# Attention in twelve slots of two heads instead of twenty-four slots of one

### Which function is being tuned?

```python
q, k, v = heads(h_ @ Wq.T + bq), heads(h_ @ Wk.T + bk), heads(h_ @ Wv.T + bv)
content   = einsum('bhqd,bhkd->bhqk', q + bias_u, k)           # 374 x 374 for each head
pos_score = rel_shift(einsum('bhqd,hpd->bhqp', q + bias_v, p)) # 374 x 511, then shifted
attn = softmax((content + pos_score) * scale)
out  = x + einsum('bhqk,bhkd->bhqd', attn, v) @ Wo.T + bo
```

### What was edited?

A slot now holds both heads of a pair for one query tile, and a batch has 12 slots. Each stage is done for the two heads one after the other over its two banks, and the semaphores count pairs. The transposes of a slot's probabilities are made in the same slot, one slot earlier than before in terms of units, and each side job has a place before (0) or behind (1) them. The positions of the next batch are spread over slots 2 to 11 and the first two of its own attention; their copies go out as two heads of one query tile at a time. The scatter on GpSimd is cut in three parts instead of two.

```diff
 def side_jobs(att, prev, nxt):
     if att:
-        jobs += [(2, "sk", 2), (5, "squ", 2), (8, "sk", 3), (11, "squ", 3)]
+        jobs += [(1, 1, "sk", 2), (2, 1, "squ", 2), (3, 1, "sk", 3), (5, 0, "squ", 3)]
     if prev:
-        jobs += [(2, "rt", 0), (4, "rb", 0), (6, "rb", 1), (7, "wo", 0), (10, "x2t", 0), (12, "gate", 0), (16, "count", 0)]
+        jobs += [(2, 0, "rt", 0), (3, 0, "rb", 0), (4, 0, "rb", 1), (5, 1, "wo", 0), (6, 1, "x2t", 0), (7, 0, "gate", 0),
+                 (9, 0, "count", 0)]
     if nxt:
-        jobs += [(0, "q", 0), (1, "k", 0), (3, "sqv", 0), (9, "sqv", 1), (13, "sqv", 2), (14, "v", 0), (15, "sk", 0),
-                 (17, "squ", 0), (18, "sqv", 3), (19, "sk", 1), (21, "squ", 1)]
+        jobs += [(0, 0, "q", 0), (0, 1, "k", 0), (1, 0, "sqv", 0), (4, 1, "sqv", 1), (7, 1, "sqv", 2), (8, 0, "sk", 0),
+                 (8, 1, "sk", 1), (9, 1, "squ", 0), (10, 0, "squ", 1), (10, 1, "sqv", 3), (11, 0, "v", 0)]
...
+            def content(b, n, where):
+                quad, t, e, pair = duo(n + 1)
+                wait(pe, scored, UNITS * b + 2 * n + 2)
...
+                for i in range(2):
+                    ins = mm(bank[i][:, 0:T], qu_stack[64 * i:64 * i + 64, pair, t * P:(t + 1) * P],
+                             k_stack[64 * i:64 * i + 64, pair, 0:T], start=True, stop=True)
+                ins.then_inc(content_ps, 1)
+            def positions(b, r):
+                pair, t = r // NT, r % NT
+                wait(pe, pos_sb, UNITS * b + 2 * r)
+                for i in range(2):
+                    ins = mm(bank[2 + i][:, :], qv_stack[64 * i:64 * i + 64, pair, t * P:(t + 1) * P],
+                             p_stack[64 * i:64 * i + 64, pair, :], start=True, stop=True)
+                ins.then_inc(pos_ps, 1)
+            def probs_transposes(b, n):
+                wait(pe, probs_ready, UNITS * b + 2 * n + 2)
+                wait(pe, probsT_sb, UNITS * b + 2 * n)
+                for i in range(2):
+                    for c in range(NT):
+                        ins = tr(bank[4 + i][:, c * P:(c + 1) * P], probs[:, i, c * P:(c + 1) * P], ident[:])
+                ins.then_inc(probsT_ps, 1)
...
+                for n in slots:                                # TensorE
+                    if (att and n < DUOS - 1) or (nxt and n == DUOS - 1):
+                        content(b, n, where)
+                    if nxt and n >= 2:
...
+                        positions(b + 1, n - 2)
+                    elif att and n < 2:
+                        positions(b, n + DUOS - 2)
+                    at, g = (b, (n - 3) // 2) if n >= 3 else (b - 1, (n - 3 + DUOS) // 2)
+                    if att if n >= 3 else started:
+                        for c in ((0, 1) if n % 2 else (2,)):
+                            weighted_values(at, g, c)
+                    for behind in range(2):
+                        if behind and att:
+                            probs_transposes(b, n)
+                        for i, (slot, where_in, name, j) in enumerate(jobs):
+                            if (slot, where_in) == (n, behind):
+                                side(b, i, name, j)
...
+                for n in slots:                                # ScalarE
+                    if nxt and n >= 3:
+                        positions_out(b + 1, n - 3)
+                    elif att and n < 3:
+                        positions_out(b, n + DUOS - 3)
+                    for i in range(2 if att else 0):
+                        act.wait_ge(scored, UNITS * b + 2 * n + i + 1)
+                        if i == 0:
+                            wait(act, probsT_ps, DUOS * b + n)
...
+                        f(probs[:, i, 0:T], score[:, i, :], ACT.Exp, bias=least[:, i:i + 1], scale=-1.0,
+                          accum_out=rowsum[:, col:col + 1]).then_inc(probs_ready, 1)
+                    for i, (at, _, name, j) in enumerate(jobs):
+                        if at == n:
                             act_side(b, i, name, j)
```

More of the change, by code:

```diff
@@ L157, in wait @@
             engine.sem_inc(alone, 1)
[L161 to L168, removed]
+ATTENTION_END = range(3)
+DUOS = UNITS // 2
+FIRST, AFTER_FIRST = range(1), range(1, DUOS)
+SHARED_SPLITS = (3, 4, 5, 6, 7, 8)
+SLOT_IN_STEP = range(3, DUOS)
 SPLIT_STEPS = {FC: (0, 1, 3, 5, 7, 9), PAIRS: range(6)}
@@ L174, with duo @@
 HP = P // QUAD
[L177 to L181, removed]
+def duo(n):
+    n = n % DUOS
+    quad, t, e = n // (2 * NT), n // 2 % NT, n % 2
+    return quad, t, e, 2 * quad + e
 def side_jobs(att, prev, nxt):
@@ L187, in side_jobs @@
     if att:
-        jobs += [(2, "sk", 2), (5, "squ", 2), (8, "sk", 3), (11, "squ", 3)]
+        jobs += [(1, 1, "sk", 2), (2, 1, "squ", 2), (3, 1, "sk", 3), (5, 0, "squ", 3)]
     if prev:
-        jobs += [(2, "rt", 0), (4, "rb", 0), (6, "rb", 1), (7, "wo", 0), (10, "x2t", 0), (12, "gate", 0), (16, "count", 0)]
+        jobs += [(2, 0, "rt", 0), (3, 0, "rb", 0), (4, 0, "rb", 1), (5, 1, "wo", 0), (6, 1, "x2t", 0), (7, 0, "gate", 0),
+                 (9, 0, "count", 0)]
     if nxt:
-        jobs += [(0, "q", 0), (1, "k", 0), (3, "sqv", 0), (9, "sqv", 1), (13, "sqv", 2), (14, "v", 0), (15, "sk", 0),
-                 (17, "squ", 0), (18, "sqv", 3), (19, "sk", 1), (21, "squ", 1)]
-    return sorted(jobs, key=lambda j: j[0])
+        jobs += [(0, 0, "q", 0), (0, 1, "k", 0), (1, 0, "sqv", 0), (4, 1, "sqv", 1), (7, 1, "sqv", 2), (8, 0, "sk", 0),
+                 (8, 1, "sk", 1), (9, 1, "squ", 0), (10, 0, "squ", 1), (10, 1, "sqv", 3), (11, 0, "v", 0)]
+    return sorted(jobs, key=lambda j: j[:2])
+PARTS_AT = {"gate": (0, 1, 1), "count": (0, 1, 2), "wo": (0, 1)}
 J_OWN, J_PREV, J_NEXT = (len(side_jobs(*(k == i for k in range(3)))) for i in range(3))
@@ L406, in build @@
         pos_ps, pos_sb = sem("pos_ps"), sem("pos_sb")
-        pos_written = [sem(f"pos_written{i}") for i in range(2)]
+        pos_written = [sem(f"pos_written{i}") for i in range(NT)]
         pos_read = [sem(f"pos_read{i}") for i in range(QUAD * NT)]
@@ L472, in _, with write_pos @@
                 load_x(b)
[L475 to L481, removed]
+            def write_pos(b, r):
+                j, t = r // NT, r % NT
+                wait(sp, pos_sb, UNITS * b + 2 * r + 2, sp_gate)
+                for i in (2 * j % QUAD, 2 * j % QUAD + 1):
+                    for t1 in range(NT):
+                        wait(sp, pos_read[NT * i + t1], 16 * (2 * b - 1 + 2 * j // QUAD))
+                sp.dma_start(pos_rows[t * P:(t + 1) * P, 2 * j:2 * j + 2, :], pos_out[:, :, t, :]).then_inc(pos_written[t], 16)
@@ L483, in read_pos @@
             def read_pos(b, quad, t):
                 wait(sp, scored, UNITS * b + QUAD * (NT * (quad - 1) + t + 1))
+                if t == 0:
+                    for t1 in range(NT):
+                        wait(sp, pos_written[t1], 16 * (4 * b + 2 * quad + 2))
                 for i in range(QUAD):
[L487 to L490, removed]
+                    sp.dma_start(pos_in[:, i, t, :], shifted(QUAD * quad + i, t)).then_inc(pos_read[NT * i + t], 16)
@@ L492, in sp_body @@
             def sp_body(b, att, prev, nxt):
                 order = []
+                if att:
+                    order += [(n + 0.4, write_pos, (b, n + DUOS - 3)) for n in range(3)]
+                    order += [(max(2 * t + 1.7, 2.6), read_pos, (b, 1, t)) for t in range(NT)]
                 if nxt:
[L495 to L498, removed]
@@ L499, in sp_body @@
-                if nxt:
-                    order += [(QUAD * (NT + t) + 5.2 if att else 23.6 + t, read_pos, (b + 1, 0, t)) for t in range(NT)]
+                    order += [(n + 0.4, write_pos, (b + 1, n - 3)) for n in range(3, DUOS)]
+                    order += [(max(2 * (NT + t) + 1.7, 8.6), read_pos, (b + 1, 0, t)) for t in range(NT)]
                 if prev:
-                    order += [(9.1, None, (b,))]
+                    order += [(6.5, None, (b,))]
                 for _, what, at in sorted(order, key=lambda o: o[0]):
@@ L723, in pad_v @@
                               v_rows[:, :, :].rearrange("p t (h d) -> p (t h) d", d=HD)).then_inc(v_pad_ready, 1)
-            EARLY, LATE = range(8), range(8, NT * TOPK)
+            EARLY, LATE, LATER = range(4), range(4, 7), range(7, NT * TOPK)
             def scatter(which):
@@ L741, in pool_body @@
             def pool_body(b, att, prev, nxt):
-                jobs = [name for _, name, _ in side_jobs(att, prev, nxt)]
+                jobs = [name for _, _, name, _ in side_jobs(att, prev, nxt)]
                 if nxt:
@@ L750, in pool_body @@
                     pad_v(b)
+                if not isinstance(b, int) or b >= 2:
+                    scatter(LATER)
                 if prev:
@@ L771, in pool_body @@
                     if isinstance(b, int) and b == B:
-                        scatter(LATE)
+                        scatter(range(4, NT * TOPK))
             PER = 1
@@ L968, in weighted_values @@
             def weighted_values(b, g, c):
```

(118 more changed lines are left out.)

### What did one profiled run look like?

The page is one execution under the profiler, slowest core; times in us unless marked ns, Lnnn a source line. Parts: engine busy times, 40 slices in busy tenths (PEclk is TensorE's granted clock), DMA queues, the critical chain, the costliest instruction groups (busy, mean ns, idle before and its releaser), DMA issues.

```text
span 1448.2 us, 26839 instructions
## 1 busy us (share of the span) xinstructions
PE 1360.5 (94%) x7585; PEld 1008.7 (70%) x7585; DVE 1021.7 (71%) x2255; ACT 992.4 (69%) x2012; POOL 659.1 (46%) x593
## 2 busy tenths in 40 slices
PE   6789999999999999999999999999989999999993
PEld 4435555555555577888888888888878888888873
DVE  3704677777657778677777787777767777777772
ACT  3466778777667465567777777777767777777761
POOL 5610042344223421012555576666646666666662
PEclk9855999999779599999999999999999999999997
DMA  2045686678577213413444344444445454444412
GB/s 71 12 173 195 222 303 230 239 248 279 207 248 266 81 35 121 132 48 107 120 101 126 93 131 137 135 135 133 134 106 139 139 139 139 139 139 139 139 16 54
DMA packets 179636, 208.01 MB, mean 144 GB/s; under 512 B 13041, under 2 KB 143088, under 8 KB 179440
## 3 DMA queue, kind: packets, MB, share of 16 engines
q1 hardware_dynamic: 158640, 191.98, 40.9%
q0 software_dynamic: 20928, 15.22, 6.4%
HBM read 135.55 MB, written 73.13 MB: 144 GB/s over the span
## 4 chain that ended last, share of the span: by engine, by line
PE 77%; DVE 7%; DMA 4%; POOL 4%; issue 4%; ACT 2%; SPq 1%; POOLq 0%; DVEq 0%; ACTq 0%
PE bank L1073 12%; PE bank L1075 12%; PE bank L1074 12%; PE bank L1092 6%; PE bank L1094 6%; PE bank L1093 6%; PE bank L1023 6%; PE bank L1007 4%; PE bank L981 3%; DMA pos_scores<-pos_out 3%; PE bank L1016 2%; DVE same L1642 2%; PE bank L941 2%; PE bank L1056 1%; DVE g_lo L1631 1%
## 5 line engine op out<-in xcount | busy, mean ns | idle before, releaser
L1302 ACT CAST g_hi<-bank 128x512 fp32r<-128x512 f32 (+2 forms) x415 | 240.5, 580 | 231.1 <-DVE bank L1675 227.4
L1631 DVE TENSOR_TENSOR g_lo<-bank,g_hi 128x512 fp32r<-128x512 f32 (+2 forms) x415 | 281.7, 679 | 148.2 <-ACT g_hi L1302 143.6
L1675 DVE TENSOR_TENSOR bank<-act_a,bank 128x512 f32<-128x512 f32 (+2 forms) x415 | 282.5, 681 | 18.6 <-PE bank L1075 8.5
L1327 ACT ACTIVATE act_a<-bank 128x512 f32<-128x512 f32 (+2 forms) x415 | 245.9, 592 | 14.5 <-PE bank L1075 10.0
L793 POOL DMA_INDIRECT token_sums<-y_rows,row_id x124 | 193.6, 1562 | 74.5 <-issue 37.1
L1075 PE MATMUL bank<-x_hi,lo_hnT 128*128 128x512 f32 (+1 forms) x550 | 216.7, 394 | 0.0
L1092 PE MATMUL bank<-g_hi,hi 128*128 128x512 f32 (+3 forms) x495 | 176.4, 356 | 9.0 <-DVE g_lo L1631 9.0
L1094 PE MATMUL bank<-g_hi,lo 128*128 128x512 f32 (+3 forms) x495 | 176.1, 356 | 0.0
L1093 PE MATMUL bank<-g_lo,hi 128*128 128x512 f32 (+3 forms) x495 | 174.6, 353 | 0.0
L738 POOL TENSOR_TENSOR lo<-raw,hi 128x768 fp32r<-128x768 f32 (+2 forms) x120 | 153.4, 1369 | 32.1 <-ACT hi L1232 32.1
L1518 DVE CUSTOM_DVE_ANT_0 score<-bank,pos_in 128x374 f32<-128x374 f32 x192 | 104.3, 543 | 78.4 <-PE bank L1007 57.9
(11 more groups left out here) (255 smaller groups left out, 2888.9 us busy)
## 6 DMA issues: line engine op xcount, KB each, us to landing
raw<-in_ffn_w SPq DMA_DIRECT2D x78, 682.5 KB
pos_scores<-pos_out SPq DMA_DIRECT2D x64, 768.0 KB, 4.1
pos_in<-pos_scores SPq DMA_DIRECT2D x192, 187.0 KB, 3.9
raw<-in_ffn_w SPq DMA_DIRECT2D x39, 640.0 KB
xe<-dispatched_x SPq DMA_DIRECT2D x23, 288.0 KB, 2.7
dispatched_x<-pad_rows SPq DMA_DIRECT2D x16, 144.0 KB, 1.9
xe<-dispatched_x SPq DMA_DIRECT2D x16, 144.0 KB, 2.2
token_sums<-y_rows,row_id POOLq DMA_INDIRECT x124, 5.3
```

The source lines that it names most:

```text
L1302: nc.scalar.copy(g_hi[0:rows, buf, 0:w], bank[3 + buf][0:rows, 0:w]).then_inc(g_hi_ready, 1)
L1327: f(act_a[0:rows, buf, 0:w], bank[buf][0:rows, 0:w], ACT.Silu).then_inc(silu_ready, 1)
L1631: v.tensor_tensor(g_lo[0:rows, buf, 0:w], bank[3 + buf][0:rows, 0:w], g_hi[0:rows, buf, 0:w].bitcast(F32), ALU.subtract).then_inc(g_lo_rea ...
L1675: v.tensor_tensor(bank[3 + buf][0:rows, 0:w], act_a[0:rows, buf, 0:w], bank[3 + buf][0:rows, 0:w], ALU.mult).then_inc(product_ready, 1)
```

### How fast was the old version?

| what | value |
|---|---|
| time, median of 3 runs | 1434.61 us (1433.69 to 1462.88) |
| profiled execution: time, span | 1449.95 us, 1448.2 us |
| TensorE busy over the span | 1360.5 us, 94% |
| VectorE, ScalarE, GpSimd busy | 71%, 69%, 46% |
| scores (first to last start) | 110.1 to 500.7 us |
| granted clock in 100 to 140, 380 to 410 and 475 to 500 us | 0.50 |

### What did the forecast say?

TensorE was taken to set attention's pace; 12 us for copies less 3 overlap and 2 idle gave +7 a batch, 49 in seven, the eighth gaining 3: about 1480 us. Two clock falls made 1510 us, range 1445 to 1600.

### What happened to the run time?

Run time went up by 11.2%.

The changed kernel took 1598.22 us (median of 4 runs, 1584.71 to 1603.50); its ratio to the kernel before is 1.1118, with a 95% interval of 1.1025 to 1.121, so it is 11% slower. The profiled execution took 1584.71 us, its span is 1582.9 us. The scores now run from 108.5 to 629.4 us instead of 110.1 to 500.7: 520.9 instead of 390.6 us, 130 of the 134.7 us by which the two spans differ; from the last score to the end it is 953.5 instead of 947.5 us, so the experts behind them are nearly as before. The medians differ by more, 162 us, as the profiled execution is the fastest of the changed kernel's four runs and, for the kernel before, one of the longer ones.

The account below looks back on a forecast made before the run.

Parts of the forecast that it names:

- the ring: Attention slots: positions wait for an eviction and two copies, TensorE idles 1.2 us in ten of twelve slots, 12 us a batch.
- The price of the clock: TensorE's clock in attention: two added falls to 0.50 behind the new gaps, some 15 us each, taking 1480 to 1510 us.
- The wait for scores: Contents in attention waiting for scores: no term in the sum, which had TensorE wait for ScalarE's eviction and copies.
- The gain: Contents and positions of a slot overlapping in different array halves: 0.79 instead of 1.04 us, 3 us a batch.
- less 14: TensorE's idle time in attention before the change: at most 2 us a batch to be removed.

### Why the prediction had the cause and not the size

**The main cause was foretold.** The prediction said that the positions of a slot wait for two copies, these for the eviction of the side job at the end of the slot before, and that TensorE stands idle for 1.2 us in ten of twelve slots. The trace after has 1.18 us in such a slot and 80.4 us in all; 7 batches of 12 us would have been 84. With ScalarE's copies put ahead of that one eviction and nothing changed on TensorE or VectorE the kernel took 1444.29 us instead of 1598.22: the ring, with what it does to the clock, is the cause of the measured slowdown, all but some 8 of 162 us by the medians.

**The price of the clock is the step that failed most.** The prediction had read one fall of the clock in the kernel before, behind a gap of 1.38 us, to 1.2 GHz for some 30 us:

```profile
377.06 0.94 PE L934 MATMUL bank<-wT,hnb 128*128 128x128 f32 x6 [1.38 <-ACT qv_stack L1221]
```

It added two further falls of 15 us each, 30 us. But the gaps come in nearly every slot, and from the first score to the last the granted clock was 0.72 in the mean, against 0.88 in the kernel before. The prediction counted falls instead of asking at which mean level a stretch would settle that is made of such gaps. Two measurements give the price. With the copies put ahead, TensorE did the same matmuls of this stretch in 314.39 us of busy time at 0.89 for which the changed kernel took 396.06 us: 82 us. With the copies where they were and the gaps filled by useless matmuls (some 100 us of them in all) the clock was 0.93 and the time 1514.40 us, 84 us less with more work done. So the clock took some 80 us, not 30.

**The wait for scores was put at nothing.** The sum had no price for contents that wait for scores, as the prediction took TensorE to be held by ScalarE alone. They waited 40.5 us, up to 3.35 us behind the output projection at the end of slot 5, since VectorE's work behind it comes ahead of the next scores. With the copies ahead, moving this projection in front of the transposes took another 14.9 us off, to 1429.39 us; but the wait itself fell only from 49.7 to 42.0 us, and most of that gain is a higher clock, 0.94 instead of 0.89.

**The gain was too small as well.** The overlap of matmuls in the two halves was taken at 3 us a batch, 24 in all. With the copies ahead TensorE was busy 313.74 of 390 us where the kernel before was busy 375.67, at a clock of 0.89 and 0.88: 62 us. The prediction had put two contents and two positions of a slot at 0.79 us instead of 1.04. At full clock the changed kernel does them in 305.32 - 304.73 = 0.59 us where no wait lies between them:

```profile
304.73 0.43 PE L1000 MATMUL bank<-k_stack,qu_stack 64*128 64x374 f32 x2 [1.66 <-DVE least L1541]
305.00 0.39 PE L1009 MATMUL bank<-p_stack,qv_stack 64*128 64x512 f32 x2
305.32 0.43 PE L983 MATMUL bank<-probsT,v_pad 118*32 118x128 f32 x8
```

That is 0.45 us less in a slot and not 0.25, by estimate 43 us in 96 slots. The transposes gain too, and this term was not in the sum: six in a row took 312.56 - 311.82 = 0.74 us, where three alone had taken 0.48 in the kernel before, 0.22 us less in each slot, by estimate 21 us. Together these are the 62 us within the accuracy of such an estimate.

**So the sum.** The prediction's 75 us were some 70 more of idle time (84 for the ring, less 14), 30 for the clock, less 24 of gain. In the two profiled executions the stretch of the scores grew by 130 us: 111 more of idle time, which is the ring and the wait for scores, and 82 for the clock, less 62 of gain. So the ring was sized right, the clock fell short by some 52 us and the scores by some 40, and a gain 38 us larger than forecast hid a part of both errors. The direction and the mechanism were right; that 1598 us still lies inside the range of 1445 to 1600 owes something to this.

**What isn't settled.** The rest of the waits for scores (42.0 us with the copies ahead and the projection moved) is not taken apart, and so it stays open whether slots of two heads can beat 24 slots of one: with both mendings the ratio to the kernel before was 0.9977, with an interval of 0.9943 to 1.0011, which is no difference.

### What carries over to other kernels?

When stages are merged, follow each bank around its full turn through every engine's program order: a copy queued behind an eviction that waits for the end of the other engine's slot closes a ring, and every engine then idles though each has time to spare. Price a gap in TensorE's work at what it does to the clock as well, and where gaps come in every slot, reckon with a lowered mean clock (here 0.72 instead of 0.88) rather than with a number of falls. When a wait is shortened, look at busy time and clock beside the wait: the gain may be mostly there. The mending may be a matter of order alone: here moving two copies ahead of one eviction was worth 154 us.

### What did the runs show of the hardware?

In the changed kernel, with gaps mostly of up to about 1.2 us in slots that took 4.5 us at full clock, TensorE's granted clock was 0.71 in the mean from 200 to 660 us, against 0.90 in the kernel before (200 to 500 us). With useless matmuls in these gaps it was 0.93: added work made the kernel 5% faster. Two contents and two positions, each pair in different halves of 64 rows, went by in 0.59 us, the time that one content and one position in the same half had taken before (0.61 us). Transposes of 128 columns took 0.48 us in a row of three and 0.74 in a row of six. Once a row is under way a transpose starts 0.11 us behind the last one in both; the rest lies at the ends of the row: in the kernel before, the first step took 0.17 us, and the last transpose started 0.20 us ahead of the matmuls with the values.
